# Input transfers of a normalise-and-whiten kernel issued from two engines instead of one

## The edit

Each of the twelve pieces is cut by columns into two halves. SyncE issues the first half and ScalarE the second, ahead of ScalarE's first activation; both halves add 16 to the piece's semaphore, and TensorE waits for 32. Of the eight row loads SyncE issues 0, 2, 4 and 6, and ScalarE 1, 3, 5 and 7. The constants, weights and stores stay with SyncE.

```diff
--- before.py
+++ after.py
@@ -60,6 +60,8 @@
 
 Piece = namedtuple("Piece", "tile first count")
 IN_PIECE = 8
+
+PARTS = 2
 PIECES = [Piece(t, lo, IN_PIECE) for t in range(NT) for lo in range(0, T_BLOCKS, IN_PIECE)]
 
 
@@ -98,7 +100,10 @@
 
 
 LOAD_ORDER = steps("""
-    piece 0 1 const 0 wb 0 piece 2 3 4 5 6 7 8 9 10 11 rows 0 1 2 3 4 5 6 7
+    piece 0 1 const 0 wb 0 piece 2 3 4 5 6 7 8 9 10 11 rows 0 2 4 6
+""")
+ACT_LOAD_ORDER = steps("""
+    piece 0 1 2 3 4 5 6 7 8 9 10 11 rows 1 3 5 7
 """)
 DVE_ORDER = steps("""
     mask 0 ap 0 comp 0 mask 1 ap 1 comp 1 ds 0 dq 0 sums 0 square 0 var 0 dev 0 devrow 0
@@ -304,6 +309,13 @@
         def ab(t):
             return "ab"[t % 2]
 
+        def piece_part(i, part):
+            p = PIECES[i]
+            lo = 0 if i == 0 else T_AT[p.tile] + p.first * BLOCK_COLS
+            hi = T_AT[p.tile] + (p.first + p.count) * BLOCK_COLS
+            step = (hi - lo) // PARTS
+            return lo + part * step, lo + (part + 1) * step
+
         def job_ends(e):
 
             s = JOBS[e]
@@ -316,10 +328,7 @@
         @block.sync
         def _(sp):
             def load_piece(i):
-                p = PIECES[i]
-                lo = T_AT[p.tile] + p.first * BLOCK_COLS
-                hi = lo + p.count * BLOCK_COLS
-                lo = 0 if i == 0 else lo
+                lo, hi = piece_part(i, 0)
                 sp.dma_start(t_buf[:, lo:hi], xt[:, lo:hi]).then_inc(piece_landed[i], 16)
 
             def load_rows(i):
@@ -620,6 +629,12 @@
 
         @block.scalar
         def _(act):
+            for kind, i in ACT_LOAD_ORDER:
+                if kind == "piece":
+                    lo, hi = piece_part(i, 1)
+                    act.dma_start(t_buf[:, lo:hi], xt[:, lo:hi]).then_inc(piece_landed[i], 16)
+                if kind == "rows":
+                    act.dma_start(cols(x_buf, *ROW_LOADS[i]), cols(x, *ROW_LOADS[i])).then_inc(rows_landed[i], 16)
             act.wait_ge(cleared, 1)
             act.activation(spark[:, 1:2], spark[:, 0:1], ACT.Sqrt).then_inc(sparked, 1)
 
@@ -677,12 +692,12 @@
 
             def piece(i):
                 p = PIECES[i]
-                pe.wait_ge(piece_landed[i], 16)
+                pe.wait_ge(piece_landed[i], 16 * PARTS)
                 at = [T_AT[p.tile] + (p.first + b) * BLOCK_COLS for b in range(p.count)]
                 gram_of(p.tile, ("piece", i), [t_buf[:, lo:lo + BLOCK_COLS].rearrange("p (c k) -> p c k", c=WIDES) for lo in at])
 
             def spare(t):
-                pe.wait_ge(piece_landed[0], 16)
+                pe.wait_ge(piece_landed[0], 16 * PARTS)
                 half = t_buf[t % 2 * SPARE:(t % 2 + 1) * SPARE, t // 2 * BLOCK_COLS:(t // 2 + 1) * BLOCK_COLS]
                 gram_of(t, ("spare", t), [half.rearrange("p (c k) -> p c k", c=WIDES)])
```

## The program it belongs to

```python
def _zca_forward(x, weight, bias, groups=16):
    ...                                    # c = 8 channels a group, M = N*H*W
    xc = xf - mu
    cov = jnp.einsum('gim,gjm->gij', xg, xg) / M + EPS * jnp.eye(c)
    e, v = jnp.linalg.eigh(cov)
    proj = jnp.einsum('gik,gk,gjk->gij', v, lax.rsqrt(e), v)
    xw = jnp.einsum('gij,gjm->gim', proj, xg).reshape(C, M)
    out = xw * weight + bias
    ...

x = x + _L0_conv_ref(_gn(x), L0_conv_weight, L0_conv_bias)   # x: (32, 128, 56, 56) f32; _gn: 32 groups of 4 channels
```

## Baseline

| what | before |
|---|---|
| median time of the runs | 69.68 us |
| time of the profiled execution | 68.46 us |
| span of the core shown (slowest of 8; 64.5 to 66.9) | 66.9 us |
| busy PE, VectorE, ScalarE | 49.1, 26.7, 17.7 us |
| the one hardware queue: bytes, share of 16 DMA engines | 19.56 MB, 87.3% |
| piece: 520 KB, issue to landing (median of 11) | 12.7 us |
| half a tile of rows: 784 KB, issue to landing (median of 8) | 24.1 us |

### Its profile

How to read it: one execution, slowest core, us unless ns; L and a number is a source line. 1 busy time by engine, 2 the same in 40 slices (tenths; PEclk the granted TensorE clock), 3 DMA queues, 4 the chain that set the end, 5 groups by cost and what they waited for, 6 DMA issues and landing times.

```text
span 66.9 us, 2078 instructions; the slowest of 8 cores (64.5 to 66.9 us)
## 1 busy us (share of the span) xinstructions
PE 49.1 (73%) x732; PEld 32.5 (48%) x732; DVE 26.7 (40%) x145; ACT 17.7 (26%) x40; POOL 2.3 (3%) x13
## 2 busy tenths in 40 slices
PE   0999864579988884699934269999999999960000
PEld 0332742558747873699924168363352747510000
DVE  1000000030042967883057983787815046691000
ACT  2600000000000100061000101389993795780000
POOL 4000008000000000000000000000000000000000
PEclk9999999999999999755579855555555555599555
DMA  0599799999999999999999999997699579999960
GB/s 0 103 272 182 215 281 331 303 323 311 316 303 338 323 313 291 345 342 326 347 304 356 262 292 337 334 380 271 253 400 379 208 289 373 395 375 342 384 241 22
DMA packets 5626, 19.69 MB, mean 294 GB/s; under 512 B 752, under 2 KB 1136, under 8 KB 5616
## 3 DMA queue, kind: packets, MB, share of 16 engines
q1 hardware_dynamic: 5616, 19.56, 87.3%
HBM read 13.13 MB, written 6.42 MB: 292 GB/s over the span
## 4 chain that ended last, share of the span: by engine, by line
PE 52%; DMA 15%; DVE 10%; issue 7%; SPq 4%; DVEq 0%
PE ps_ring L666 44%; DMA t_buf<-xt 15%; PE ps_solve L666 8%; SPq L323 2%; DVE out_buf L553 2%; SPq L334 2%; DVE second L439 1%; DVE masked L382 1%; SPq L332 1%; DVE rate L458 1%; DVE rec L446 1%; DVE moving L402 1%; DVE moving L395 1%; DVE v L417 0%; DVE m_sq L413 0%
## 5 line engine op out<-in xcount | busy, mean ns | idle before, releaser
L666 PE MATMUL ps_ring<-t_buf 128*64 128x65 f32 (+1 forms) x400 | 17.0, 247 | 4.5 <-DMA t_buf<-xt 2.8
L666 PEld LDWEIGHTS ps_ring<-t_buf 128*64 128x64 f32 (+1 forms) x400 | 15.3, 159 | 7.2 <-issue 6.9
L666 PE MATMUL ps_ring<-x_buf,a_mat 32*32 32x392 f32 x256 | 16.9, 819 | 0.0
L651 ACT ACTIVATE out_buf<-ps_ring,fin_add 128x392 f32<-128x392 f32 x24 | 12.6, 597 | 4.9 <-PE ps_ring L666 4.7
L666 PEld LDWEIGHTS ps_ring<-x_buf,a_mat 32*32 32x32 f32 x256 | 7.4, 134 | 5.1 <-issue 4.2
L666 PE MATMUL ps_ring<-filler 128*128 128x512 f16 x20 | 8.0, 533 | 1.6 <-DVE filler L377 1.6
L382 DVE TENSOR_TENSOR masked<-ps_ring,cst 128x64 f32<-128x64 f32 x4 | 0.9, 224 | 20.7 <-PE ps_ring L666 20.7
L628 ACT ACTIVATE root<-v 128x6 f32<-128x6 f32 x2 | 0.4, 210 | 26.3 <-DVE dev L421 26.3
L553 DVE TENSOR_SCALAR out_buf<-ps_ring,fin_add 128x392 f32<-128x392 f32 x8 | 4.8, 624 | 4.2 <-ACT fin_add L644 2.8
L666 PEld LDWEIGHTS ps_ring<-filler 128*128 128x128 f16 x20 | 2.3, 125 | 4.8 <-issue 4.3
L517 DVE SCALAR_TENSOR_TENSOR gj<-outer,rinv,gj 128x56 f32<-128x56 f32 x16 | 4.4, 277 | 0.4
(11 more groups left out here) (59 smaller groups left out, 31.1 us busy)
## 6 DMA issues: line engine op xcount, KB each, us to landing
x_buf<-x SPq DMA_DIRECT2D x8, 784.0 KB, 24.1
out<-out_buf SPq DMA_DIRECT2D x15, 392.0 KB, 3.7
t_buf<-xt SPq DMA_DIRECT2D x11, 520.0 KB, 12.7
t_buf<-xt SPq DMA_DIRECT2D x1, 650.0 KB, 5.9
out<-out_buf SPq DMA_DIRECT2D x2, 196.0 KB, 4.2
cst<-const SPq DMA_DIRECT2D x1, 171.5 KB, 7.8
wb<-scale_bias SPq DMA_DIRECT2D x1, 9.0 KB, 8.5
```

The lines of the kernel that those rows point to most:

```text
L651: act.activation(dst, src, ACT.Identity, bias=bias).then_inc(finished["act"], 1)
L666: return pe.matmul(out_, lhsT, rhs, start=start, stop=stop, skip_group_check=True)
```

## Forecast, written ahead of the run

It took arriving bytes to bound the kernel where the change acts, then VectorE's chain, then TensorE at the lower clock. Gain and loss cancelled (0.9 minus 0.85), giving 69.8 us, range 68.7 to 71.2.

## Timing with the edit

New time over old: 1.036, so slower.

The changed kernel takes 71.9 us (median of four runs, 71.27 to 72.63) against 69.78 us before (four runs, 69.37 to 70.2). The ratio is 1.036, 95% interval 1.024 to 1.048: slower, outside the forecast range of 68.7 to 71.2 us. Ratios and intervals leave out executions in which the cores of one die ran longer at a lower granted clock, and the profiled execution of the changed kernel, 72.63 us, is one of these. Its slowest core spans 71.2 us (66.9 before). The profiled execution of the kernel before took 68.46 us, less than any of its four runs above, so the stages of these two lie further apart than the medians do. What follows rests on landing times and starts that other executions of the experiments repeat.

The account below looks back on a forecast made before the run.

Parts of the forecast that it names:

- The change reaches the end only through when pieces 2 to 5 land.: Load of the first group: bytes arriving bound it there, and a shift in these landings passes on nearly whole.
- These cancel: 0.9 minus 0.85.: Load: 0.9 us won from 5 to 7 us against 0.6 to 1.1 us lost by SyncE's halves behind constants and weights.
- A second queue has no idle engine to feed.: Steady part of the load: DMA engines already full, 0.97 busy at 318 GB/s, bytes the same.
- Smaller packets may cost a little: Piece loads in halves: the smaller packets may cost a little, no size given.
- the case for slower: Halves slower or ScalarE blocked past 22 us, first group 1.5 us later, TensorE's clock falls earlier: 71.3 us; slower by over 1%: 0.34.
- a blocked ScalarE: ScalarE issuing 16 transfers before its first activation: blocked past 22 us, against an estimate of free by about 16 us.
- one delay of 1.5 us: First group, in the strongest way to the slower side: it comes 1.5 us later, ending at 71.3 us.

## Review

### Why the prediction was wrong

**The cause.** The kernel became 3.6% slower because SyncE's half of a piece lands long after ScalarE's, and TensorE needs both. The DMA engines gave both queues the same number of packets (340 and 342 from 8.3 to 11.8 us; 245 and 248 from 27 to 33.5 us), so the queue whose rows are short falls behind in bytes (0.31 against 0.63 MB, 0.70 against 1.34 MB). That happened twice. SyncE's half of piece 2 stood behind the constants and weights with their short rows and landed at 14.0 us, 3.0 us behind its other half; and SyncE's half of piece 11, the last one, shared the engines with the long rows for the application that ScalarE had gone on to issue, and landed at 33.5 us where the whole piece had landed at 27.8. The first delay reached every core: the first group's sample sums start 2.5 us later and the first job of the application 3.0 us later (medians of the cores). The second made TensorE wait on four of eight cores, for 1.0 to 3.4 us, and not on the two that ended last, as these came to piece 9 only at 32 us. With the constants moved behind piece 5 the first group was back in time, seven of eight cores waited for piece 11, and the kernel still took 72.2 us. With the rows put back on SyncE alone it took 71.78 us (70.46 to 72.35, too scattered for an interval), and with both edits 70.63 us, 1.012 of the kernel before (1.002 to 1.022) where the change had 1.036 (1.024 to 1.048). So by the middle values these two placements together carry about two thirds of the loss (2.4 of 3.6%; an estimate from the two intervals leaves room for anything from a quarter to all of it). How their part divides between them is not shown by the times, and the rest of the loss is open.

**"The change reaches the end only through when pieces 2 to 5 land."** This step, that nothing behind the first group's six pieces can hold up the end, failed in its "only". What the first group lost did pass on whole (2.5 us at its sums, 3.0 at the first job). But the second group's pieces, 6 to 11, had seemed to have slack, as before the change they had landed by 27.8 us and TensorE came to piece 9 at about 28. The slack was read off the old landing times, and the change moves those too: giving half the rows to ScalarE lets them overtake SyncE's last halves, and the last one lands 5.9 us later (median of the cores). With the constants out of the way, this alone held the time at 72.2 us.

**"These cancel: 0.9 minus 0.85."** A gain of 0.9 us, the other queue's pieces filling a slow stretch from 5 to 7 us, was set against a loss of 0.6 to 1.1 us, SyncE's halves coming late behind the constants. Both terms missed, and in place of nothing piece 2 started 1.7 us later (median of the cores), and the first group's sample sums 2.5 us. The gain did not come: from 2 to 10 us the cores moved 229 GB/s in the mean, against 245 before. The stretch had been misread. It was not the constants that were slow there: on the core shown, from 5 to 7 us, the kernel before moved rows of pieces (11 packets of 94 under 2 KB), and the constants and weights went from 7 to 10 us (305 of 443):

```profile
DMA packets 94, 0.36 MB, mean 180 GB/s; under 512 B 11, under 2 KB 11, under 8 KB 94
```

```profile
DMA packets 443, 0.76 MB, mean 253 GB/s; under 512 B 177, under 2 KB 305, under 8 KB 443
```

And the engines were not idle from 5 to 7 us: they were slow while busy all the time (a DMA share of 1.03). The loss had the right mechanism, SyncE's halves behind the constants while ScalarE's queue runs ahead, and the wrong size: 180 to 350 KB moved too early were allowed for, one to two times the bytes of the constants and weights. The queues share packets and not bytes: by 14.0 us, when SyncE's half of piece 2 had landed, ScalarE's queue had moved 1.57 MB, some 0.7 MB of it for pieces behind piece 2.

**"A second queue has no idle engine to feed."** This held: from 10 to 27 us the cores moved 298 GB/s with two queues and 314 before. The Trainium skill, "DMA: Bandwidth & Descriptors", section "Issuing engines are not separate DMA queues", says as much: transfers run on the same 16 DMA engines whichever engine started them. The lower rate belongs to the halves and not to the second queue (298 GB/s with both halves on SyncE's queue), and it cost no time there: 0.9997 of the kernel before (0.9947 to 1.0048).

**"Smaller packets may cost a little", and the case for slower: a lower rate, a blocked ScalarE, an earlier fall of the clock, 71.3 us.** The side was right and its reasons were not. The short rows alone cost nothing measurable, as above. ScalarE was free at 14.6 us (forecast 16), well ahead of its first root. The clock did fall behind the late piece 2, to 0.62 in the window 14 to 18 us on the slowest core; with eight dense products more ahead of piece 2 it stayed at 1.00, and the first group's sums were no earlier (23.2 against 23.1 us).

**The range.** Its upper end, 71.2 us, held one delay of 1.5 us. The measured 71.9 us has a first group that is 2.5 us later, and behind it a second delay that held the time at 72.2 us when the first was taken away.

### What to carry to other kernels

A single queue is also an order: in the kernel before, all 22 loads landed in the order of their issue, on all eight cores. A consumer that waits for halves from two queues waits for the slower one. Before a transfer is split over two queues, list what stands ahead of and beside each half, in rows and not in bytes alone, since a queue with short rows loses to one with long rows. A piece that has slack under the old order has to be checked again under the new one; and moving constants behind the data that is needed first helped here without any second queue (0.980 of the time before, 0.964 to 0.996).

### What the runs showed of the hardware

The even split by packets was not expected: it let rows of 6,272 bytes take 1.34 MB while the other queue, mostly with rows of 2,080 bytes, took 0.70 MB, with 245 and 248 packets.

TensorE also stops at a fixed place of its program, inside piece 8, for 0.9 to 2.0 us on seven of eight cores of the kernel before, with nothing that the profile shows to wait for. Its timeline there, on core 0 of the kernel before and of the kernel with eight dense products more:

```profile
24.85 1.03 PE L666 MATMUL ps_ring<-t_buf 128*64 128x65 f32 x27
27.34 0.34 PE L666 MATMUL ps_ring<-t_buf 128*64 128x65 f32 x5 [1.46 <-issue]
```

```profile
29.20 0.80 PE L681 MATMUL ps_ring<-t_buf 128*64 128x65 f32 x19
31.93 0.57 PE L681 MATMUL ps_ring<-t_buf 128*64 128x65 f32 x13 [1.93 <-issue]
```

Eight dense products more ahead of it move the stop eight instructions earlier in the piece (27 and 5 become 19 and 13), so it hangs on the place in the instruction stream and not on the data. The page lists a queue for instructions (q8, 6 packets, 0.10 MB) on the same DMA engines. On core 0 of the kernel before, its one packet of this stretch starts in the window 25.0 to 25.1 us and takes 0.91 us of one engine (56.8% of 16 engines over 0.1 us):

```profile
q8 instruction: 1, 0.02, 56.8%
```

TensorE goes on 1.4 us after that packet's end. The same holds in all the traces of this case, eight kernels with eight cores each: on the 54 cores where TensorE stops there for over 0.3 us, it goes on 1.0 to 1.6 us after the end of that packet, and on the other ten the packet had ended 1.5 to 2.6 us before TensorE came to this place. So it fits on every core that TensorE waits for that queue; no run moved the packet by itself.
